# Early-fusion model: the routed experts' second product lags one block more, their rows are loaded earlier, embedding is grouped, and scratch buffers are filled in a later stage

**Profile.** The page is one execution under the profiler, slowest core; times in us unless marked ns, Lnnn a source line. Parts: engine busy times, 40 slices in busy tenths (PEclk is TensorE's granted clock), DMA queues, the critical chain, the costliest instruction groups (busy, mean ns, idle before and its releaser), DMA issues. The chain is left out here.

```text
span 1734.1 us, 29315 instructions
## 1 busy us (share of the span) xinstructions
PE 1237.2 (71%) x9995; PEld 912.2 (53%) x10026; DVE 846.0 (49%) x2018; ACT 606.8 (35%) x1286; POOL 331.9 (19%) x323
## 2 busy tenths in 40 slices
PE   4699999740599999838844366665638899677775
PEld 3566666630256565516633245554627477566665
DVE  1646666440011111158979899999684312112221
ACT  0033433320122222113334388887566221122221
POOL 2001111007740000067600000000000540233332
PEclk8779999555699999959875555555555899899998
DMA  8000000054221111011101100000000920111100
GB/s 284 8 2 1 0 0 0 1 155 97 65 58 44 37 48 33 24 44 42 38 21 59 48 26 21 24 20 3 1 0 1 283 56 21 37 37 37 34 21 5
DMA packets 79862, 75.20 MB, mean 43 GB/s; under 512 B 23474, under 2 KB 71454, under 8 KB 79086
## 3 DMA queue, kind: packets, MB, share of 16 engines
q1 hardware_dynamic: 49172, 45.03, 9.1%
q0 software_dynamic: 22624, 22.99, 4.9%
q10 hardware_dynamic: 8000, 6.32, 1.3%
HBM read 41.93 MB, written 26.50 MB: 39 GB/s over the span
## 5 line engine op out<-in xcount | busy, mean ns | idle before, releaser
L855 DVE TENSOR_TENSOR m_hid<-m_p_a,m_silu 128x448 f32<-128x448 f32 x64 | 40.0, 624 | 307.4 <-ACT m_silu L842 307.4
L1940 ACT ACTIVATE r_hid<-rb_p_h,r_own 128x128 f32<-128x128 f32 x192 | 53.0, 375 | 177.6 <-PE rb_p_h L1923 177.6
L1908 PE MATMUL rb_p_y<-r_down,r_hid 128*128 x384 | 78.6, 359 | 49.8 <-ACT r_hid L1940 49.8
L770 POOL DMA_INDIRECT expert_in<-m_xn_all,m_to_row x64 | 83.4, 1303 | 112.0 <-issue 112.0
L1957 DVE TENSOR_TENSOR r_biased<-rb_p_y,r_b_down 128x192 f32<-128x192 f32 x32 | 11.4, 357 | 179.7 <-PE rb_p_y L1908 179.7
L1908 PEld LDWEIGHTS rb_p_y<-r_down,r_hid 128*128 128x128 f32 x384 | 68.0, 206 | 57.3 <-issue 57.3
L802 PE MATMUL m_p_y<-m_down,m_hid 128*112 128x192 f32 x512 | 87.3, 329 | 7.1 <-DVE m_hid L855 7.1
L929 POOL DMA_INDIRECT q_got<-expert_out,from_row x64 | 85.2, 1331 | 24.7 <-issue 13.9
L1336 PE MATMUL q_p_r<-q_y_qk,q_x_b 128*128 128x512 bf16 x64 | 35.6, 556 | 75.3 <-ACT q_o_all L1307 56.1
L802 PEld LDWEIGHTS m_p_y<-m_down,m_hid 128*112 128x112 f32 x512 | 82.3, 177 | 10.9 <-DVE m_hid L855 10.9
L842 ACT ACTIVATE m_silu<-m_p_g 128x448 f32<-128x448 f32 x64 | 34.8, 543 | 130.0 <-PE m_p_g L816 130.0
(11 more groups left out here) (383 smaller groups left out, 3078.6 us busy)
## 6 DMA issues: line engine op xcount, KB each, us to landing
m_xin<-expert_in SPq DMA_DIRECT2D x16, 336.0 KB, 3.3
expert_out<-m_y ACTq DMA_DIRECT2D x16, 336.0 KB, 2.8
r_down<-in_down SPq DMA_DIRECT2D x9, 576.0 KB
expert_in<-e_zero POOLq DMA_DIRECT2D x5, 1024.0 KB, 15.0
q_y_qk<-q_i_qk SPq DMA_DIRECT2D x32, 144.0 KB, 2.0
q_i_qk<-q_y_qk SPq DMA_DIRECT2D x32, 144.0 KB, 2.0
m_up<-in_up SPq DMA_DIRECT2D x16, 256.0 KB, 8.1
r_up<-in_up SPq DMA_DIRECT2D x18, 192.0 KB
```

The source lines that it names most:

```text
L770: pool.indirect_dma_start(out=g.xg[:, :], out_offset=bass.IndirectOffsetOnAxis(ap=to_row[:, k, s:s + 1], axis=0), in_=g.xn_all[:, s, :], i ...
L855: nc.vector.tensor_tensor(hid[:, j % 2, f], p_a[:, f % 2, 0:SLOT], silu[:, f % 2], ALU.mult)\
L1908: last = nc.tensor.matmul(p_y[:, (j - 1) % 2, 0:D], hid[:, (j - 1) % 2, k], one(down[:, :, tile_at(k)], e_m), start=k == 0, stop=k == NF - 1)
L1940: nc.scalar.activation(hid[:, j % 2, k], p_h[:, j % 2, k % 2, k // 2 * BLK:k // 2 * BLK + BLK], ACT.Gelu, bias=own[:, j % 2, UP + f_:UP + ...
```

**Timings so far.**

- time, median of 3 runs: 1724.68 us (1724.02 to 1735.35)
- the profiled execution: 1735.91 us, its span 1734.1 us
- TensorE matmul busy: 1237.2 us (71%)
- VectorE busy: 846.0 us (49%)
- ScalarE busy: 606.8 us (35%)
- GpSimd busy: 331.9 us (19%)
- embedding stage, in the trace: 0 to about 74 us
- common expert of the last stage: about 1344 to 1474 us
- routed experts of the last stage: about 1475 to 1734 us

**Computes.**

```python
h = tok_ref(x, W)                                # 2-D DCT of 16x16 patches, then a 768 -> 192 projection
h = concat([h, txt_ref(x_txt, ...)], axis=1)     # table[token] * sqrt(192) + positional encoding
h = h + attn0(layernorm(h))                      # random-feature attention, 12 heads, causal
h = h + moe_top2(layernorm(h))                   # 8 experts, top 2, limited capacity
h = h + attn1(layernorm(h))                      # attention with fake quantisation
h = h + ffn1(layernorm(h))                       # 9 experts, top 1 beside a common one:
# ffn1:
#   p, r   = max, argmax of softmax(x @ Ws + bs)
#   out_e  = gelu(x @ W1[e] + b1[e]) @ W2[e] + b2[e]        (192 -> 768 -> 192)
#   result = out_0                        where r == 0
#            p * out_r + (1 - p) * out_0  elsewhere
```

**Patch.** Three things are changed together.

1. Routed experts: at step n TensorE transposes block n, then does the `up` products of block n-1, then the `down` products of block n-2 (before: transposes of n, `down` of n-1, `up` of n). ScalarE and VectorE shift with it. The ring of loaded rows `xin` has 8 buffers in place of 4, the loop body covers 8 blocks in place of 4, and SyncE's loads are unrolled. The first 4 loads are issued in the common expert's part, before the store of the sixth group of four sequences, behind a wait for all the scatters.
2. Embedding: image tiles rotate through three PSUM buffers in place of one; one-hot matrices are built for 4 sequences in one instruction; scale and add are done for 2 sequences in one instruction.
3. The fill of the scratch buffers moves from GpSimd's queue in `embed` to SyncE's queue in `rfm_attention`, behind the loads of that stage's weights.

```diff
 # embed
-                for k in range(0, n, per):
-                    m = min(per, n - k) // 128
-                    pool.dma_start(flat[k:k + 128 * m].rearrange("(p m) -> p m", p=128), zero[:, 0:m]).then_inc(g.s_xg0, 16)
...
-                pool.dma_start(g.xs.rearrange("(c p) d -> p c d", p=128),
-                               blank[:].unsqueeze(1).broadcast_to([128, 32, D + 2])).then_inc(g.s_xg0, 16)
-                pool.wait_ge(g.s_xg0, 16 * (g.XG0 + 1))
...
-                    if t:
-                        te.wait_ge(s_img, t)
+                    if t > 2:
+                        te.wait_ge(s_img, t - 2)
...
-                    if has(0):
-                        wait(v, s_txt, at(base, j - 3))
-                        nc.vector.tensor_scalar(hot[:, j % STEPS, NI:L], one(tok, n), float(VOCAB - 1), rows[:, 0:1],
-                                                ALU.min, ALU.is_equal).then_inc(s_hot, 1)
+                    if has(0) and j % STEPS == 0:
+                        wait(v, s_txt, at(base, j - STEPS))
+                        nc.vector.tensor_scalar(hot[:, j // STEPS, :, NI:L], span(tok, at(base, j), STEPS), float(VOCAB - 1), rows[:, 0:1],
+                                                ALU.min, ALU.is_equal).then_inc(s_hot, STEPS)
+                    if has(3) and j % 2:
+                        m = at(base, j - 3)
                         v.wait_ge(s_txt, at(base, j - 1))
+                        nc.vector.scalar_tensor_tensor(out=span(g.h, m, 2), scalar=scale[:, 0:1],
+                                                       in0=p_txt[0:L, (j - 3) % PER // 2, 0:2 * D].rearrange("p (s d) -> p s d", s=2),
+                                                       in1=pe[:].unsqueeze(1).broadcast_to([L, 2, D]),
+                                                       op0=ALU.mult, op1=ALU.add).then_inc(s_h, 2)
 # rfm_attention, SyncE
                 sp.dma_start(mask[:], a["causal"][:, :]).then_inc(s_w, 16)
+                sp.wait_ge(s_w, 16 * 5)
+                sp.wait_ge(s_zero, 1)
...
+                for k in range(0, g.SLOTS * D, per):
+                    n = min(per, g.SLOTS * D - k) // 128
+                    sp.dma_start(flat[k:k + 128 * n].rearrange("(p m) -> p m", p=128), zero[:, 0:n]).then_inc(s_fill, 16)
+                sp.wait_ge(s_blank, 2)
+                sp.dma_start(g.xs.rearrange("(c p) d -> p c d", p=128),
+                             blank[:].unsqueeze(1).broadcast_to([128, 32, D + 2])).then_inc(s_fill, 16)
+                sp.wait_ge(s_fill, 16 * (g.XG0 + 1))
 # moe_shared, SyncE in the common expert's part
                     for s in range(0, B, OUT):
+                        if s == B * 5 // 8:
+                            sp.wait_ge(s_sc, 16 * B)
+                            for n in range(EARLY):
+                                sp.dma_start(xin[:, n], xs[:, n]).then_inc(s_xin[n], 16)
                         sp.wait_ge(s_add, s + OUT)
 # moe_shared, SyncE in the routed part
+                    for n in range(EARLY, NB):
+                        wait(sp, s_xt, n - EARLY)
+                        wait(sp, s_yd[n % 2], (n - RING + 2) // 2 * 16)
+                        sp.dma_start(xin[:, n % RING], xs[:, n]).then_inc(s_xin[n % RING], 16)
 # moe_shared, TensorE in the routed part
                             last.then_inc(s_xt, 1)
                         if has(1):
-                            te.wait_ge(s_hid, (m + 1) * NF)
-                            wait(te, s_bias, at(base, j - 2))
-                            for k in range(NF):
-                                last = nc.tensor.matmul(p_y[:, (j - 1) % 2, 0:D], hid[:, (j - 1) % 2, k],
-                                                        one(down[:, :, tile_at(k)], e_m), start=k == 0, stop=k == NF - 1)
-                            last.then_inc(s_mm2, 1)
-                        if has(0):
-                            te.wait_ge(s_xtc, n + 1)
-                            te.wait_ge(s_own, n + 1)
-                            wait(te, s_hid, at(base, j - 1) * NF)
+                            te.wait_ge(s_xtc, n)
+                            te.wait_ge(s_own, n)
+                            wait(te, s_hid, at(base, j - 2) * NF)
                             for f in range(NF // 2):
...
                             last.then_inc(s_h, 1)
-                    pipeline(te, NB, 1, emit)
+                        if has(2):
+                            te.wait_ge(s_hid, u * NF)
+                            wait(te, s_bias, at(base, j - 3))
+                            for k in range(NF):
+                                last = nc.tensor.matmul(p_y[:, j % 2, 0:D], hid[:, j % 2, k],
+                                                        one(down[:, :, tile_at(k)], e_m), start=k == 0, stop=k == NF - 1)
+                            last.then_inc(s_mm2, 1)
+                    pipeline(te, NB, 2, emit, RING)
```

More of the change, by code:

```diff
@@ L55, in one, with span @@
     return v.rearrange(f"p o {names} -> p (o {names.split()[0]}) {' '.join(names.split()[1:])}".rstrip())
+def span(t, n, size):
+    return t[:, n:n + size] if isinstance(n, int) else t[:, bass.ds(n, size)]
 def wait(eng, sem, value):
@@ L212, in emit @@
                         tile = base // PER if isinstance(base, int) else te.snap(base // PER)
[L213 to L218, removed]
+                        te.wait_ge(s_hot, at(base, j // STEPS * STEPS + STEPS))
+                        wait(te, s_h, at(base, j // 2 * 2 - 6))
+                        p = p_txt[0:L, j // 2, j % 2 * D:j % 2 * D + D]
+                        nc.tensor.matmul(p, hot[:, j // STEPS, j % STEPS, :], table[:], start=True, stop=False)
+                        nc.tensor.matmul(p, pick[:, j], one(img, tile), start=False, stop=True).then_inc(s_txt, 1)
                 pipeline(te, B, 0, emit, PER)
@@ L254, in emit @@
                 def emit(base, j, has):
-                    n = at(base, j)
-                    if has(0):
-                        wait(v, s_txt, at(base, j - 3))
-                        nc.vector.tensor_scalar(hot[:, j % STEPS, NI:L], one(tok, n), float(VOCAB - 1), rows[:, 0:1],
-                                                ALU.min, ALU.is_equal).then_inc(s_hot, 1)
-                    if has(2):
-                        v.wait_ge(s_txt, at(base, j - 1))
[L262 to L268, removed]
+                    if has(0) and j % STEPS == 0:
[4 more added lines that the diff above has]
+                        m = at(base, j - 3)
+                        v.wait_ge(s_txt, at(base, j - 1))
+                        nc.vector.scalar_tensor_tensor(out=span(g.h, m, 2), scalar=scale[:, 0:1],
+                                                       in0=p_txt[0:L, (j - 3) % PER // 2, 0:2 * D].rearrange("p (s d) -> p s d", s=2),
+                                                       in1=pe[:].unsqueeze(1).broadcast_to([L, 2, D]),
+                                                       op0=ALU.mult, op1=ALU.add).then_inc(s_h, 2)
+                    if has(5) and j % 2:
+                        v.wait_ge(s_h, at(base, j - 3))
+                        for k in (j - 5, j - 4):
+                            nc.vector.bn_stats(one(g.stats, at(base, k)), one(g.h, at(base, k))).then_inc(g.s_mv[0], 1)
+                pipeline(v, B, 5, emit, PER)
 def rstd(nc, g, stage, block_sems):
@@ L332, in rfm_attention @@
         att_t = sb("att_t", [KH + 1, 2, 2, L])
+        zero, blank = sb("zero", [128, 2048]), sb("blank", [128, D + 2])
+        s_zero, s_blank, s_fill = sem("a_zero"), sem("a_blank"), sem("a_fill")
         p_xv = ps("p_xv", [128, 512])
@@ L352, in _ @@
                 sp.dma_start(mask[:], a["causal"][:, :]).then_inc(s_w, 16)
+                sp.wait_ge(s_w, 16 * 5)
+                sp.wait_ge(s_zero, 1)
+                flat = g.xg.rearrange("a c -> (a c)")
+                per = 128 * 2048
+                for k in range(0, g.SLOTS * D, per):
[5 more added lines that the diff above has]
+                sp.wait_ge(s_fill, 16 * (g.XG0 + 1))
             @block.gpsimd
@@ L360, in _ @@
                 nc.gpsimd.memset(feat[:], 0.0).then_inc(s_ones, 1)
+                nc.gpsimd.memset(zero[:], 0.0).then_inc(s_zero, 1)
+                nc.gpsimd.memset(blank[:], 0.0).then_inc(s_blank, 1)
+                pool.wait_ge(s_blank, 1)
+                nc.gpsimd.memset(blank[:, D:D + 1].bitcast(I32), NO_TOKEN).then_inc(s_blank, 1)
                 pool.wait_ge(s_ones, 4)
@@ L1641, in moe_shared @@
     NB = 32
-    assert NB >= (B * L + R * (BLK - 1)) // BLK and NB % STEPS == 0
+    assert NB >= (B * L + R * (BLK - 1)) // BLK and NB % 8 == 0
     NF, GS = HID // 128, 4
     NG = B // GS
-    OUT = 4
+    OUT, RING, EARLY = 4, 8, 4
     with ExitStack() as ctx:
@@ L1656, in moe_shared @@
         s_rw = sem("rw")
+        xin = sb("xin", [BLK, RING, D + 2])
+        s_xin = [sem(f"b_xin{q}") for q in range(RING)]
+        xs = g.xs.rearrange("(c p) d -> p c d", p=BLK)
         def tile_at(k):
@@ L1887, in _ @@
```

(70 more changed lines are left out.)

37 lines of the change are left out of this document (8 added, 29 removed).

**Predicted.** It took the routed experts' chain of up products, gelu and down products as the limit there. 60 us there, 12 and 4 in the embedding, together about 76 us: 1724.7 - 76 = 1649 us, within 1628 to 1676.

**After the run.** Change in run time: -3.9%.

The changed kernel took 1658.34 us (median of 4 executions, 1652.38 to 1673.14) against 1724.68 us for the kernel before (median of the three that count); the ratio is 0.961, with a 95% interval from 0.952 to 0.970.

The account below looks back on a forecast made before the run.

Parts of the forecast that it names:

- main cause: Routed experts: with down products one block later, the 49.8 us TensorE waits for the gelu go almost whole.
- The rival of a loop held by GpSimd's gather and scatter: Routed loop held by GpSimd's round trip or loop-body dispatch, late fills delaying attention: 1730 us; no chance of its own.
- the routed term: Routed experts: gelu wait, steadier clock and rows loaded ahead, less one unfilled step, sum to 60 us less.
- the earlier start: Routed experts: rows loaded ahead take away about 6 us of the 9.16 us idle before the first transposes.
- a steadier clock: Routed experts: a dense TensorE keeps its clock, saving an estimated 8 us of its 186 us busy.
- one unfilled step: Routed experts: the added lag costs one unfilled step, about 3 us.
- The embedding's start: Embedding: without the fills, loads land before 30 us and text sequences start at about 32, not 44.35: 12 us less.
- The grouping: Embedding, its 32 sequences: grouped VectorE work and a warm clock give perhaps 4 us more.
- The step that failed: Attention stage: the moved fills run under it, as it loads little beside its weights; the embedding's 16 us count in full.

**Why the prediction was right, and where it missed.**

**The forecast and the outcome.** It said 1649 us, within 1628 to 1676, as a sum of 60 us in the routed experts and 16 us in the embedding. The time was 1658 us: 66 us less than before's 1724.68 us instead of 76. The main cause was right. Two terms of the routed part were mis-sized, and one step failed: that the embedding's gain would stand in the total, since "the fills then run under the attention stage, which loads little beside its weights". That the total came so near is in part luck: the routed experts gained 12.6 us more than forecast, which made up for most of the embedding's lost 16 us.

**Main cause: the gelu came out of TensorE's chain.** In the kernel before, the down products of a block waited for the gelu of the same block, 49.8 us in all, and the forecast said that these go almost whole. They went whole: TensorE's idle time between the first up and the last down product fell from 49.8 to 0.03 us, and the block from about 7.1 to 5.36 us. The rival of a loop held by GpSimd's gather and scatter, or by the dispatch of the longer loop body, did not come: either would leave TensorE idle. With the order alone put back, and ring, early loads, long loop body and everything else of the change kept, the wait returned with 49.5 us, the routed part took 253.1 us in place of 186.8, and the time was 0.994 of before (0.986 to 1.002).

**The size of the routed term.** Forecast 60 us, measured 72.6 us in the profiles. Of its parts, the idle time (50) and the earlier start (6, measured 6.0: the first up product came 2.1 instead of 8.2 us after the stage began) were right. TensorE's busy time was forecast to fall by 8 us through a steadier clock; it fell by 16.9 us, and the traces show of what. Before, five down groups, one about every 44 us, took 3.3 to 3.5 us in place of 2.2, and each made its block about 1.6 us longer: 8.1 us, the forecast's 8. After, the stretch from 1500 us on is at a granted clock of 1.00 throughout. A block without such a dip kept TensorE busy for 5.58 us before (7.11 with 1.53 of idle) and takes 5.36 us after: 0.22 us less, some 7 us over the 32 blocks, which the forecast left out. These 0.22 us stand at the transposes: as the last ahead of the wait they held TensorE for 0.44 us, and in the dense order the next products start 0.22 us after them. The remaining 2 us fit the start of the stretch, where the clock was at 0.50 for the first 11 us before and at a mean of 0.74 over the first 13 us after. The 3 us charged for one unfilled step were not lost, as TensorE used that step for the next block's transposes and up products. With the order alone put back, the clock over the routed part was at 0.92 again. The Trainium skill, "TensorE: Matmul & The Clock Gate", section "HAM oscillation — how this bites in real kernels", describes a loop in which TensorE's wait for a load in every turn returns it to the lower clock. The trace agrees in direction only: with waits of about 1.5 us in each block the clock dipped about every sixth block, and without waits it did not.

**The embedding's start.** Forecast: the text part starts at about 32 us in place of 44.35 us once the fills no longer hold its loads up. It started at 28.82 us, and the stage ended 18.0 us earlier. That it needed the moved fills is shown by the run with only the fills put back: the start was at 43.42 us again, and the stage ended at 74.0 us against 74.8 before. How much of the 15.5 us is owed to the three image buffers, without which the image products may set a later start, was not measured.

**The grouping.** Forecast: up to 4 us from grouped VectorE work and a warm clock. Grouping gave next to nothing by itself, by the same run. In the changed kernel, four sequences take 3.25 us in the steady loop:

```profile
38.38 0.56 PE L201 MATMUL e_p_txt<-e_table,e_hot 70*93 70x192 f32 x2 [0.40 <-DVE e_hot L242]
...
41.63 0.56 PE L201 MATMUL e_p_txt<-e_table,e_hot 70*93 70x192 f32 x2 [0.40 <-DVE e_hot L242]
```

That is 0.81 us for each; before, once the clock was up, each took 0.75 us. TensorE now waits for VectorE's one-hot matrix once in four sequences (0.40 us in both rows). What the text part did gain, 2.6 us (from first product to the end of the stage 27.5 instead of 30.0 us), goes with the clock: it was at 1.00 from the first text product on, and before at 0.50 for the first 7 us at least.

**The step that failed.** The forecast took the attention stage's length as given. In the profiles it was 11.2 us longer, so that most of the embedding's 18 us went back, and the kernel with the routed part alone changed ran as fast (0.958) as the whole change (0.961). It was not the moved fills: with the fills in the embedding again, the attention stage took 263.9 us, and its clock rose as late. It was TensorE's clock: at the head of that stage it is at half speed, and the time at which it rises varies, 36 to 40 us into the stage before, 68 to 72 us after. With unused products added that bring the clock up within 16 us of the stage's start, the stage took 254.5 us with the fills under it and 256.7 us without, and the whole change was 16.2 us faster than the routed part alone (1651.25 against 1667.41 us). So the embedding's gain is real, but it is paid out only where the clock does not take it back. The products are no free cure: they made the whole change 7 us faster, and the routed part alone, whose stage took 234 to 246 us without them by the estimate below, 11 us slower.

**What stays open.** Why the clock rose later in the profiles with the changed embedding. An estimate from the spans, with all other stages as long as in each kernel's profile, gives the attention stage 234 to 251 us in seventeen of eighteen executions with the old embedding (263 us in the other) and 249 to 277 us in the ten with the new one, wherever the fills were; executions for which the same estimate gives over 300 us are left aside on both sides. That looks like more than chance, but what in the embedding would do it was not tried. Whether the later down products gain as much with the ring of 4 and the short loop body was not run either. Of the top-2 experts' 4.5 us, 4.2 stand in one row of the two pages, TensorE's idle time ahead of its transposes until rows of `expert_in` are loaded (76.2 us before, 80.4 after); why these loads took longer was not followed up.

**What to carry to other kernels.**

When one engine bounds a loop and waits in every turn for another engine's answer to its own last work, let it take that answer one turn later, and check that buffers allow it: the idle time in front of that one group is the gain to expect, here 49.8 us, and the clock's dips and the gap that opens around each wait come on top, here about 15 us. Move bulk transfers that nobody waits for soon out of the stretch in which the first loads are waited for; here that moved the text part up by 15 us. Before you count such a gain, look at the length of the next stage in several executions: a stage whose clock rises late can swallow it. A few unused products at its head made the time steady, but in the kernel with the routed part alone they cost 11 us: measure with and without them.

**What the runs showed of the hardware.**

The length of the first attention stage is not fixed by its code. In some executions TensorE's clock stayed at 0.50 through the whole stage, 377 us, of which TensorE was busy for 358; in others it rose to 1.00 after some tens of us and stayed there until about the last 10 to 20 us, for a stage of 250 to 264 us in the profiles. Neither the late fills nor the changed embedding is needed for the low clock: it also came, with 377 us, where both were as before. The Trainium skill, "TensorE: Matmul & The Clock Gate", section "What's actually happening", says that the half-rate state is the default and that activity releases it. By that rule a stage in which TensorE is so busy should come to full speed early; the measurement decides, and here it often did not. With unused products put one behind another at the stage's head and ahead of its first sequences, the clock was at 1.00 within the first 16 us of the stage in both profiles and stayed there up to about its last 20 us, and the four executions of each of the two kernels lay within 4.1 us.
